# A four-layer graph network: segment flags spread over the heads by a product, and message sums placed behind all parts of a round

### What is the reference?

```python
h = jnp.maximum(_layernorm(x, axis=-1), 0.0)
x = x + _L0_gnn_ref(h, edge_index, ...)       # segment sum of h[src], then two products and a batch norm
x = x + _L1_gnn_ref(...)                      # two mean aggregations with products
xs = (x @ W_src + b_src).reshape(n, HEADS, HD)          # the third layer, on its normalised input
xd = (x @ W_dst + b_dst).reshape(n, HEADS, HD)
e = xs[src] + xd[dst]
e = jnp.where(e >= 0, e, NEG_SLOPE * e)
logits = jnp.einsum('ehc,hc->eh', e, att)
m = jax.ops.segment_max(logits, dst, num_segments=n)
ex = jnp.exp(logits - m[dst])
alpha = ex / jax.ops.segment_sum(ex, dst, num_segments=n)[dst]
out = jax.ops.segment_sum(xs[src] * alpha[:, :, None], dst, num_segments=n)
x = x + _L3_gnn_ref(...)                      # two relational layers: gathers from a table of 8 x 3125 rows
```

### What does the change do?

- The DRAM table `seg_e` and its 8 copies are gone. A round loads the 13 rows of flags from `seg_tile`, and TensorE spreads them over the 8 heads with a product of 0/1 weights (`heads`) into PSUM (`spread_flags`); ScalarE copies the first quarter to SBUF (`firsts`), and VectorE's scans read the other three quarters from PSUM.
- TensorE's order in a round: two parts, the turn of the alphas, the flags, three parts, the turn of the logits, and then all message sums of the round before. ScalarE takes all five parts, the exponential, and then copies the sums. To that end `rl` has five buffers in place of two, and `hot` two in place of one.
- The tables `xs_t` and `xd_t` are stored in two halves as they are made; the constant rows are stored during the second layer.
- Behind the rounds, the division by the segments' sums is done after the transposes, on 128 partitions in place of 8.

```diff
-        seg_e = dram("seg_e", [IT, HEADS, U, SEG])
...
         def store_windows():
-            nc.sync.wait_ge(*s_seg.now())
-            for h in range(HEADS):
-                s_seg.did(nc.sync.dma_start(seg_e[:, h, :, :].rearrange("i k s -> i (k s)"),
-                                            seg_tile[0:ET, :].rearrange("(i k) s -> i (k s)", k=U)))
             nc.sync.wait_ge(*stepped)
...
+        s_one = Dma(sem("s_scale_ones"))
+        for lo, n in ((0, P), (P, P), (2 * P, PW * HEADS // P - 2 * P)):
+            s_one.did(nc.sync.dma_start(scale_t.rearrange("(a b) h -> a (b h)", b=P // HEADS)[lo:lo + n, :], ones[0:n, :]))
+        s_tab.did(nc.sync.dma_start(xd_t[NP:NP + P, 0:P], ones[:, :]))
+        s_tab.did(nc.sync.dma_start(xd_t[NP:NP + P, P:RW], ones[:, 0:HEADS]))
...
-        hot, hotT, relb, msg = (work[:, HOTS + j * U * P:HOTS + (j + 1) * U * P] for j in range(4))
+        *hot, hotT, relb, msg = (work[:, HOTS + j * U * P:HOTS + (j + 1) * U * P] for j in range(5))
...
-        rl = tmp(attend, "positive", [P, 2, 3 * P])
+        rl = tmp(attend, "positive", [P, len(PARTS), 3 * P])
...
-        flags = tmp(attend, "round_flags", [KH, 2, SEG])
+        flags = tmp(attend, "round_flags", [U, 2, SEG])
+        heads = tmp(attend, "tile_heads", [U, HEADS, U])
+        firsts = tmp(attend, "segment_begins", [KH, P])
...
-        product([(HT, w_sd[:, :])], plus_row(both, b_sd), A.now(), per_bank=1, width=2 * RW)
-        nc.sync.wait_ge(*V.now())
+
+        def store_tables(tiles, m):
+            if tiles[-1] in (NT // 2, NT - 1):
+                lo, hi = (0, NT // 2 + 1) if tiles[-1] < NT - 1 else (NT // 2 + 1, NT)
+                nc.sync.wait_ge(*m)
+                for table, cols in ((xs_t, slice(0, RW)), (xd_t, slice(RW, 2 * RW))):
+                    s_tab.did(nc.sync.dma_start(table[lo * P:hi * P, :].rearrange("(t p) d -> p t d", p=P),
+                                                both[:, lo:hi, cols]))
+            return m
+
+        product([(HT, w_sd[:, :])], plus_row(both, b_sd, store_tables), A.now(), per_bank=1, width=2 * RW)
...
-        s_tab.did(nc.sync.dma_start(xs_t.rearrange("(t p) d -> p t d", p=P), both[:, :, 0:RW]))
-        s_tab.did(nc.sync.dma_start(xd_t[0:NP, :].rearrange("(t p) d -> p t d", p=P), both[:, :, RW:2 * RW]))
-        s_tab.did(nc.sync.dma_start(xd_t[NP:NP + P, 0:P], ones[:, :]))
-        s_tab.did(nc.sync.dma_start(xd_t[NP:NP + P, P:RW], ones[:, 0:HEADS]))
-        ones_rows = scale_t.rearrange("(a b) h -> a (b h)", b=P // HEADS)
-        s_one = Dma(sem("s_scale_ones"))
-        for lo in range(0, PW * HEADS // P, P):
-            n = min(P, PW * HEADS // P - lo)
-            s_one.did(nc.sync.dma_start(ones_rows[lo:lo + n, :], ones[0:n, :]))
...
+        A.did(nc.scalar.activation(heads[:, :, :], ident[0:U, 0:U].unsqueeze(1).to_broadcast([U, HEADS, U]), ACT.Copy))
...
-                nc.sync.wait_ge(alpha_n, r - 1)
-            nc.sync.dma_start(flags[:, r % 2, :], seg_e[r].rearrange("h k s -> (h k) s")).then_inc(s_flag[r % 2], 16)
+                nc.sync.wait_ge(flag_n, r - 1)
+            nc.sync.dma_start(flags[:, r % 2, :], seg_tile[r * U:(r + 1) * U, :]).then_inc(s_flag[r % 2], 16)
...
+        def add_part(r, c):
+            lo, hi = PARTS[c]
...
+        def turn_alphas(r):
+            nc.tensor.wait_ge(alpha_n, r + 1)
+            nc.tensor.transpose(pb[4][:, P:P + KH], alpha[:, :], ident[0:KH, 0:KH]).then_inc(bt_n, 1)
+
+        def spread_flags(r):
+            nc.tensor.wait_ge(s_flag[r % 2], 16 * (r // 2 + 1))
+            nc.tensor.matmul(pb[5][0:KH, 0:SEG], heads[:, :, :].rearrange("k h j -> k (h j)"), flags[:, r % 2, :],
+                             start=True, stop=True).then_inc(flag_n, 1)
...
         def add_edges():
             T.need(reled, V.now())
-            for r in range(IT + 1):
-                for c, (lo, hi) in enumerate(PARTS):
-                    if r < IT:
-                        q = NPARTS * r + c
-                        if c == 0:
-                            nc.tensor.wait_ge(hotT_n, r + 1)
-                            nc.tensor.wait_ge(s_win[r % 2], 16 * U * (r // 2 + 1))
-                        if q > 1:
-                            nc.tensor.wait_ge(rl_n, q - 1)
-                        nc.tensor.wait_ge(s_rows[r % RING][c], 16 * (hi - lo) * (r // RING + 1))
-                        nc.tensor.matmul(pb[2 + q % 2][:, 0:(hi - lo) * RW], ident[:, :],
-                                         rows[r % RING][:, lo * RW:hi * RW], start=True, stop=False)
-                        for k in range(lo, hi):
-                            m = nc.tensor.matmul(pb[2 + q % 2][:, (k - lo) * RW:(k - lo + 1) * RW],
-                                                 hotT[:, k * P:(k + 1) * P], win[r % 2][:, k * RW:(k + 1) * RW],
-                                                 start=False, stop=(k == hi - 1))
-                        m.then_inc(edge_n, 1)
-                    if r and c == 0:
-                        nc.tensor.wait_ge(alpha_n, r)
-                        nc.tensor.transpose(pb[5][:, 0:KH], alpha[:, :], ident[0:KH, 0:KH]).then_inc(bt_n, 1)
-                    if r and c:
-                        sum_messages(r - 1, c - 1)
+            for r in range(IT):
+                add_part(r, 0)
+                add_part(r, 1)
                 if r:
-                    sum_messages(r - 1, NPARTS - 1)
-                if r < IT:
-                    nc.tensor.wait_ge(lg_n, NPARTS * (r + 1))
-                    nc.tensor.matmul(pb[4][0:KH, 0:P], line[:, :], ident[:, :], start=True, stop=False)
-                    nc.tensor.matmul(pb[4][0:KH, 0:P], lgs[:, :], ident[:, :], start=False, stop=True).then_inc(lt_n, 1)
+                    turn_alphas(r - 1)
+                spread_flags(r)
+                for c in range(2, NPARTS):
+                    add_part(r, c)
+                turn_logits(r)
+                if r:
+                    for c in range(NPARTS):
+                        sum_messages(r - 1, c)
+            turn_alphas(IT - 1)
+            for c in range(NPARTS):
+                sum_messages(IT - 1, c)
...
-            if q > 1:
-                nc.scalar.wait_ge(lg_n, q - 1)
+            if r:
+                nc.scalar.wait_ge(lg_n, q - NPARTS + 1)
...
             for r in range(IT + 1):
+                if r < IT:
+                    for c in range(NPARTS):
+                        positive_part(r, c)
+                        if c == 2:
+                            nc.scalar.wait_ge(flag_n, r + 1)
+                            nc.scalar.activation(firsts[:, :], pb[5][0:KH, 0:P], ACT.Copy).then_inc(first_n, 1)
+                    nc.scalar.wait_ge(z_n, r + 1)
+                    nc.scalar.activation(ex[:, :], ex[:, :], ACT.Exp).then_inc(exp_n, 1)
                 if r:
                     at = nc.values_load_multi_w_load_instructions(
                         pairrow[0:1, r - 1, 0:U], engines=(ENG.Activation,), min_val=0, max_val=PW - P,
                         skip_runtime_bounds_check_because="made on the chip from the tiles' first nodes")[1]
-                for c in range(NPARTS):
-                    if r < IT:
-                        positive_part(r, c)
-                    if r and c:
-                        put_sums(r - 1, c - 1, at)
-                if r:
-                    put_sums(r - 1, NPARTS - 1, at)
-                if r < IT:
-                    nc.scalar.wait_ge(z_n, r + 1)
-                    nc.scalar.activation(ex[:, :], ex[:, :], ACT.Exp).then_inc(exp_n, 1)
+                    for c in range(NPARTS):
+                        put_sums(r - 1, c, at)
...
-            fl = flags[:, r % 2, :]
-            begins, finishes, keeps, times = (fl[:, j * P:(j + 1) * P] for j in range(4))
+            fl = pb[5][0:KH, 0:SEG]
+            finishes, keeps, times = (fl[:, j * P:(j + 1) * P] for j in (1, 2, 3))
             back = slice(None, None, -1)
             logitsT = pb[4][0:KH, 0:P]
             nc.vector.wait_ge(lt_n, r + 1)
-            nc.vector.wait_ge(s_flag[r % 2], 16 * (r // 2 + 1))
-            nc.vector.tensor_tensor_scan(top[:, :], begins, logitsT, -BIG, ALU.add, ALU.max).then_inc(scan_n, 1)
+            nc.vector.wait_ge(first_n, r + 1)
+            nc.vector.tensor_tensor_scan(top[:, :], firsts[:, :], logitsT, -BIG, ALU.add, ALU.max).then_inc(scan_n, 1)
...
             for r in range(IT + 1):
-                for c in range(NPARTS):
-                    if r < IT:
+                if r < IT:
+                    logits_part(r, 0)
+                if r:
+                    messages(r - 1)
+                if r < IT:
+                    for c in range(1, NPARTS):
                         logits_part(r, c)
-                    if r and c == 0:
-                        messages(r - 1)
-                if r + 1 < IT:
-                    turned_hots(r + 1)
-                if r < IT:
+                    if r + 1 < IT:
+                        turned_hots(r + 1)
```

(74 more changed lines are left out.)

### Where does the old version spend its time?

How to read it: one execution, slowest core, us unless ns; L and a number is a source line. 1 busy time by engine, 2 the same in 40 slices (tenths; PEclk the granted TensorE clock), 3 DMA queues, 4 the chain that set the end, 5 groups by cost and what they waited for, 6 DMA issues and landing times.

```text
span 4710.3 us, 40832 instructions
## 1 busy us (share of the span) xinstructions
PE 2980.5 (63%) x11896; PEld 2021.0 (43%) x11896; DVE 2033.3 (43%) x3606; ACT 667.0 (14%) x1739; POOL 2397.4 (51%) x2459
## 2 busy tenths in 40 slices
PE   3126658599667777777744666666666666666665
PEld 2125544355445555555532333333333343343333
DVE  7227759655577777777755111111111211111111
ACT  1013330100033333333312000000001000000000
POOL 3000000000077777777710777777775677777776
PEclk7657879799888888888867555555556655555555
DMA  3134455255366656556603222222223322222222
GB/s 110 84 131 202 202 235 226 101 244 224 104 173 166 172 167 167 164 169 168 169 10 101 64 53 53 52 53 52 53 53 95 94 53 52 53 53 53 52 53 56
DMA packets 300331, 533.63 MB, mean 113 GB/s; under 512 B 68120, under 2 KB 239498, under 8 KB 294498
## 3 DMA queue, kind: packets, MB, share of 16 engines
q1 hardware_dynamic: 222330, 369.05, 22.2%
q0 software_dynamic: 77792, 161.98, 14.0%
HBM read 414.06 MB, written 129.95 MB: 115 GB/s over the span
## 4 chain that ended last, share of the span: by engine, by line
PE 34%; DMA 26%; DVE 16%; issue 10%; POOL 6%; ACT 3%; another core or an unknown queue 3%; SPq 0%; ACTq 0%; DVEq 0%; POOLq 0%
DMA edge_buffers<-rel_t,relidx 24%; PE sums L554 8%; POOL edge_buffers L526 6%; PE sums L710 6%; PE sums L1024 3%; PE sums L999 3%; PE sums L996 3%; PE sums L631 3%; DVE degree_parts L734 3%; PE sums L627 2%; DVE round_buffers L1108 2%; PE sums L1279 1%; DVE round_buffers L1071 1%; DVE segment_inverse L1120 1%
## 5 line engine op out<-in xcount | busy, mean ns | idle before, releaser
L526 POOL DMA_INDIRECT edge_buffers<-rel_t,relidx x1612 | 1535.8, 953 | 695.6 <-PE sums L554 427.4
L554 PE MATMUL sums<-edge_buffers 128*128 128x128 f32 x3224 | 1263.4, 497 | 769.6 <-DMA edge_buffers<-rel_t,relidx 766.7
L554 PEld LDWEIGHTS sums<-edge_buffers 128*128 128x128 f32 x3224 | 806.0, 312 | 1228.0 <-issue 1227.6
L949 POOL DMA_INDIRECT round_buffers<-xs_t,srcs x806 | 805.4, 999 | 612.8 <-DMA xd_t<-ones 352.6
L537 DVE TENSOR_SCALAR edge_buffers<-iota,rel 128x128 f32<-128x128 f32 x1612 | 334.2, 297 | 1653.5 <-PE sums L554 1643.7
L710 PE MATMUL sums<-adj_chunk,H 128*128 128x448 f32 x1050 | 406.1, 549 | 24.3 <-DMA adj_chunk<-adj 22.3
L833 POOL IOTA trio<- 128x806 int32 x1 | 0.8, 807 | 824.4 <-DVE H L493 824.4
L996 PE MATMUL sums<-round_buffers,ident 128*128 128x408 f32 x620 | 285.7, 547 | 56.6 <-DVE piece_flags L1140 36.6
L999 PEld LDWEIGHTS sums<-round_buffers 128*128 128x128 f32 x1612 | 282.3, 227 | 88.8 <-issue 79.1
L710 PEld LDWEIGHTS sums<-adj_chunk,H 128*128 128x128 f32 x1050 | 204.0, 195 | 226.6 <-issue 202.7
L579 ACT ACTIVATE trio<-sums,c_L_b 128x896 f32<-128x896 f32 x2 | 2.0, 1008 | 2048.6 <-PE sums L510 2048.6
(11 more groups left out here) (260 smaller groups left out, 2629.2 us busy)
## 6 DMA issues: line engine op xcount, KB each, us to landing
adj_chunk<-adj SPq DMA_DIRECT2D x19, 5600.0 KB, 16.1
adj<-adj_window SPq DMA_DIRECT2D x21, 3850.0 KB, 11.2
round_buffers<-xd_t SPq DMA_DIRECT2D x806, 68.0 KB
round_buffers<-rel_tile SPq DMA_DIRECT2D x62, 832.0 KB, 4.8
edge_buffers<-rel_t,relidx POOLq DMA_INDIRECT x1612, 2.5
rel_t<-edge_buffers SPq DMA_DIRECT2D x50, 512.0 KB, 5.3
seg_e<-seg_tile SPq DMA_DIRECT2D x8, 1612.0 KB
round_buffers<-xs_t,srcs POOLq DMA_INDIRECT x806
```

What stands on the lines that cost most here:

```text
L526: nc.gpsimd.indirect_dma_start(slot(t), None, table[:, :], bass.IndirectOffsetOnAxis(ap=index[:, t:t + 1], axis=0)).then_inc(slot_sem(t), 16)
L554: nc.tensor.matmul(sums[:, bass.ds(place[k], P)], slot(t), round_hots(i)[:, k, :], start=False, stop=False).then_inc(summed_n, 1)
L949: nc.gpsimd.indirect_dma_start(rows[r % RING][:, k * RW:(k + 1) * RW], None, xs_t[:, :], bass.IndirectOffsetOnAxis(ap=srcs[:, t:t + 1], ax ...
```

### What were the times without the change?

| what | value |
|---|---|
| time, median of 3 runs | 4706.29 us (4704.9 to 4706.52) |
| the profiled execution, its span | 4711.64 us, 4710.3 us |
| TensorE (PE) busy over the span | 2980.5 us, 63% |
| VectorE (DVE) | 2033.3 us, 43% |
| GpSimd (POOL) | 2397.4 us, 51% |
| ScalarE (ACT) | 667.0 us, 14% |
| stretch 97 to 139 us | PE busy 30.01, DVE 39.10, ACT 14.71 us |
| stretch 139 to 301 us | PE busy 3.16, DVE 6.64, ACT 0.32 us; DMA 75 GB/s |
| stretch 301 to 677 us | PE busy 254.26, DVE 254.18, ACT 139.36 us; DMA 200 GB/s |
| stretch 1400 to 2300 us (rounds of the attention) | PE busy 647.49, DVE 667.27, ACT 327.79, POOL 677.30 us |

### What was expected?

The prediction took copies in SyncE's queue to stall the edge-count building and GpSimd's gather rate to cap the rounds' gain. Sum: 4706 - 160 (stall) - 15 (rounds) - 7 (tables) - 9 (reciprocal) = 4515 us, range 4480 to 4555 us.

### Faster or slower?

Change in run time: -2.8%.

The changed kernel takes 4571.91 us (median of 4 runs, 4568.61 to 4579.29) against 4706.41 us (4704.9 to 4708.69): a ratio of 0.9716, 95% interval 0.9699 to 0.9733. It is 134.5 us faster, where 191 us were forecast; the time lies above the range of 4480 to 4555 us. The profiled execution after took 4579.29 us, the longest of the four, with a span of 4578.0 us.

A forecast was written before the change was run, and what follows sets the result against it.

The forecast's parts named there:

- a stall of 161.55 us: Edge-count building: nothing on the chain runs from 139 us until ScalarE may write the third window; removal gains about 160 us.
- The reason given for the stall: Edge-count building: eight copies into seg_e hold SyncE's queue for 149.46 us, with two window stores behind them until 301 us.
- the gain in the rounds: Attention's 62 rounds: VectorE needs some 16.7 us per round against about 17.4 us; 15 us gained, 20 us loss possible.
- The strongest case against: Attention rounds: message sums delay the next first part over 3 us more, giving back 190 us; about 4720 us; slower 0.02.
- The small terms: Around the attention's rounds: 7 us from a shorter wait before the first gather, 9 us from a shorter reciprocal.
- The wait for the tables: Before the attention's first gather: tables stored in halves and constant rows stored earlier shorten the wait by 7 us.
- the end of the attention: The 10.22 us reciprocal on 8 partitions becomes a short one on 128, with 13 more small transposes: 9 us gained.
- the cap on the gain: Attention rounds: GpSimd's 13 gathers take 16.25 us per round, so its rate limits the gain to about 1 us per round.

### Why was the prediction right in direction and wrong in size?

**The main cause of the gain is the end of a stall of 161.55 us while the edge counts were built, and that was right.** The building ends 154.7 us earlier, of 160 us forecast. Shown: with the eight copies kept but issued from GpSimd's queue instead of SyncE's, the same bytes moved and the building still ended 149.9 us earlier (the kernel took 4577.18 us).

**The reason given for the stall was incomplete.** The prediction held that the window stores stood behind the copies in SyncE's queue. They did, but with the copies left in that place and only their access pattern cut so that the outermost dimension is 16 instead of 62, the stall was gone too and the kernel took 4544.28 us, less than the changed kernel with all its other work (0.9668 of the kernel before run beside it, against 0.9716). In the kernel before the copies kept 12.5% of the 16 DMA engines busy, two of them, at about 54 GB/s. At that rate their 13.2 MB last some 244 us, until about 289 us; this is an estimate from the two figures. The first window's store starts at 121 to 123 us in the kernels without the stall. Here it was issued at 195.44 us, when SyncE was through with the copies, and then took 105.1 us to land, against a median of 11.3 us in the changed kernel (the columns are KB of one and us from issue to landing; first the store issued between 60 and 300 us before, then all 21 after):

```profile
adj<-adj_window SPq DMA_DIRECT2D x1, 3850.0 KB, 105.1
```

```profile
adj<-adj_window SPq DMA_DIRECT2D x21, 3850.0 KB, 11.3
```

Spread out, the copies ran at over 300 GB/s and were over before the first window was ready. The stall needed both: slow copies, and stores issued behind them.

**The step that failed is the gain in the rounds.** The prediction counted 16.7 us of VectorE's time per round in the new order, took 15 us off for the 62 rounds and thought a loss of 20 us possible; measured, the rounds took 36.8 us more (17.98 instead of 17.40 us each). This term accounts for 51.8 us of the 58.7 us by which the 132.3 us between the two profiles fall short of the 191 us forecast. The prediction said that the order delays the next round's first part, but its 16.7 us leave no room for that delay; how they were counted it does not say. The message sums have two PSUM banks and wait for ScalarE's copies, and these begin 3.3 us after the turn of the logits (1511.60 to 1514.88 us), behind the exponential and a 0.89 us gap. TensorE reached the next round's first part 7.9 us after that turn (1519.46 us), past the end of the alphas, and VectorE stood idle for 4.37 us. That the held-back first part is the cause is shown by moving this part alone, in TensorE's and ScalarE's order, ahead of the sums: VectorE's idle time for the parts fell from 295.6 to 33.5 us, a round took 16.70 us and the kernel 4493.26 us, 78.7 us less than the changed kernel. TensorE's granted clock has a share in these means: over the rounds it was 0.86 before, 0.88 in the changed kernel and 0.92 with the part moved. In rounds with a clock between 0.90 and 0.95 the move still gains 0.67 of the 1.28 us; the rest came with rounds at a higher clock.

**The strongest case against, as the prediction named it, had the right mechanism.** It spoke of sums paced by ScalarE's copies that hold back the first part by over 3 us per round beyond today's, and put the loss at 190 us. The hold was as large (4.37 us in one round, where VectorE had not waited for this part before), but nearly all of it took the place of waits for later parts, 3.59 us in one round of the kernel before. The order alone cost 0.45 us per round (17.89 against 17.44 us with the flags loaded and the copies issued from GpSimd's queue in both), and 0.63 us in rounds with a clock of 0.90 or more.

**The flags' product has no price of its own in the prediction, and in the new order it costs little:** 0.09 us per round in the mean (17.98 against 17.89 us with the flags loaded), which is within the 0.21 us by which kernels with the same rounds differed, and 0.24 us in rounds with a clock of 0.90 or more. With the old order put back beside the product a round took 18.68 us, 1.24 us more than with the flags loaded, and the kernel 4622.06 us. There the product stands in front of a part that VectorE waits for; that this is the reason is argued from one round, and not shown apart from ScalarE's copy and the scans that read PSUM.

**The small terms held.** The wait for the tables fell by 6.0 us (7 forecast), the end of the attention by 9.2 us (9 forecast; the reciprocal went from 10.22 to 0.81 us). Not foreseen were 6.0 us lost in the first layers, told below, and 5.4 us gained in the rest, of which 4.8 us are the gathers of the relational layers (2088.7 to 2083.9 us). GpSimd's 13 gathers of a round were put at 16.25 us, from a row of 0.95 us and a gap of 0.30 us; the mean of a gather in that profile is 0.999 us, which makes 16.9 us, so the cap on the gain was nearer half a us per round than one.

### What carries over to other kernels?

A stretch in which no engine works and the chain shows only a queue is the first place to look; ask there not only what stands behind what, but what share of the DMA engines the transfer in front keeps busy, since cutting an access pattern can be worth as much as removing the copy (here 155 us of the kernel's time). Work that is moved out of a loop's critical stretch must be followed to its own pacemaker: the sums were 4.9 us of products on TensorE in the round shown, but ScalarE, which empties their banks, set their end, and what stands behind them in TensorE's order waits with them. The same added product cost 1.24 us per round in one order and 0.09 us in the other. Before means per round are compared to a few tenths of a us, look at the granted clock of each round: three kernels with the same rounds took 17.23 to 17.44 us here.

### What did the runs show of the hardware that was not expected?

- Eight copies between DRAM tensors, of 1612 KB each with 62 outermost rows, held SyncE's queue for 149.46 us and used 12.5% of the DMA engines; with 16 outermost rows the same bytes took 30.04 us to issue and ran at over 300 GB/s. A store issued behind slow copies can land in two steps: from 222 to 232 us the kernel before moved 346 GB/s, then until 297 us 63 GB/s. The 3.46 MB of those 10 us are close to fourteen sixteenths of one store of 3850 KB (3.45 MB). That would fit a store whose shares on the idle engines pass while those on the two busy ones wait, but the trace does not tell shares of a transfer apart.
- 5 of the 6.0 us lost in the first layers are TensorE's clock. The same products of the first layer's end ran in these stretches (columns: us, busy time and count of PE, PEld, DVE, ACT and POOL, granted clock, DMA share, GB/s), before and after:

```profile
877.00:896.00 19.00, 13.88 (x34) 5.89 (x32) 3.58 (x2) 4.16 (x7) 0.00 (x0) 0.91 0.74 302
```

```profile
723.00:747.00 24.00, 18.88 (x33) 7.73 (x34) 3.58 (x2) 4.16 (x7) 0.00 (x0) 0.66 0.59 239
```

  A pair of products took 0.91 us at 2.4 GHz, or 1.67 us for as long as the clock stayed at 1.2 GHz. The kernel before with its copies issued from GpSimd's queue has the same 0.67 in this place; the four other kernels whose building ended early do not lose these 5 us, and one of them has 0.89. The wait of TensorE for VectorE just before does not tell them apart: it was 2.91 us before, 3.70 us and 3.65 us in the two that lost, but 4.27 to 4.46 us in three that did not, where the clock was back at 2.4 GHz after three pairs of products. What decides it stays open. The profiled execution of the changed kernel was 7.4 us above the median of its four, so this loss need not stand in the others.
- In both kernels that issued the eight copies from GpSimd's queue, every later gather took 952 ns (median), long after the copies had ended, against 947 ns in the kernel before and 944 ns in the four other kernels measured. Over the 1612 gathers of the relational layers that makes 2098.9 us against about 2084 us. What causes it stays open.
